# Layer-0 projections of K, V and Q as single fp32 products, with movable statistics and products, in a two-layer transformer kernel

**Profile.** The page is one execution under the profiler, slowest core; times in us unless marked ns, Lnnn a source line. Parts: engine busy times, 40 slices in busy tenths (PEclk is TensorE's granted clock), DMA queues, the critical chain, the costliest instruction groups (busy, mean ns, idle before and its releaser), DMA issues.

```text
span 261.4 us, 6384 instructions; the slowest of 8 cores (257.9 to 261.4 us)
## 1 busy us (share of the span) xinstructions
PE 235.8 (90%) x2343; PEld 174.0 (67%) x2343; DVE 200.1 (77%) x426; ACT 142.9 (55%) x285; POOL 139.9 (54%) x162
## 2 busy tenths in 40 slices
PE   8987658799998998899999998999899979999993
PEld 6736325556776685666867786787675777888782
DVE  2379998799999998899989957867632647778882
ACT  3572864537886476782477747754654304544230
POOL 2407863978857798778972746122215883511210
PEclk9999776999999999999999999999999979999999
DMA  7991335762272214425230000000000000000001
GB/s 143 270 260 30 90 79 136 171 168 64 65 183 62 63 27 105 114 45 120 72 91 4 3 3 0 3 0 4 1 0 3 0 0 3 1 1 3 0 5 38
DMA packets 13656, 15.86 MB, mean 61 GB/s; under 512 B 2982, under 2 KB 8626, under 8 KB 13626
## 3 DMA queue, kind: packets, MB, share of 16 engines
q1 hardware_dynamic: 13466, 15.39, 24.2%
q10 hardware_dynamic: 160, 0.07, 0.1%
HBM read 8.85 MB, written 0.31 MB: 35 GB/s over the span
## 4 chain that ended last, share of the span: by engine, by line
PE 40%; DVE 22%; issue 11%; DVEq 10%; DMA 6%; POOL 4%; SPq 3%; ACT 3%; POOLq 0%; ACTq 0%
PE ps_s L627 11%; DVE nmx L1030 6%; DVE rcs L1016 5%; DMA table<-in_wmod 4%; PE ps_m L703 4%; DVEq L1043 4%; PE ps_s L586 3%; DVEq L993 3%; PE ps_m L645 3%; PE ps_m L659 2%; DVE v_lo L1023 2%; POOL k L1240 2%; DMA k<-rcs 2%; DVE p_lo L359 2%; PE ps_m L621 2%
## 5 line engine op out<-in xcount | busy, mean ns | idle before, releaser
L359 POOL TENSOR_TENSOR p_lo<-probs 128x512 f16<-128x512 f32 x48 | 50.9, 1080 | 18.3 <-ACT probs L822 18.3
L627 PE MATMUL ps_s<-blank 128*128 128x256 f16 x377 | 46.8, 273 | 0.0
L822 ACT ACTIVATE probs<-ps_s 128x1024 f32<-128x1024 f32 x32 | 32.7, 1023 | 17.1 <-PE ps_s L586 16.9
L1030 DVE TENSOR_REDUCE nmx<-ps_m 128x2 f32<-128x1024 f32 x32 | 38.2, 1218 | 3.9 <-PE ps_m L557 3.8
L627 PEld LDWEIGHTS ps_s<-blank 128*128 128x128 f16 x377 | 36.6, 98 | 5.5 <-issue 0.8
L634 PE MATMUL ps_m<-blank 128*128 128x256 f16 x158 | 25.1, 307 | 8.9 <-DVE rcs L1016 4.9
L586 PE MATMUL ps_s<-q,k 64*128 64x256 f32 x256 | 32.9, 376 | 0.0
L1016 DVE TENSOR_TENSOR rcs<-ps_m,cossin 128x1024 f32<-128x1024 f32 x24 | 28.1, 1216 | 3.3 <-DMA k<-rcs 1.9
L375 POOL TENSOR_TENSOR rcs<-rcs 128x512 f32<-128x512 f32 x21 | 27.3, 1314 | 4.6 <-DVE rcs L1016 4.5
L634 PEld LDWEIGHTS ps_m<-blank 128*128 128x128 f16 x158 | 15.5, 110 | 19.0 <-DVE rcs L1016 6.0
L586 PEld LDWEIGHTS ps_s<-q,k 64*128 64x128 f32 x256 | 24.6, 188 | 3.1
(11 more groups left out here) (224 smaller groups left out, 525.9 us busy)
## 6 DMA issues: line engine op xcount, KB each, us to landing
k<-rcs SPq DMA_DIRECT2D x64, 64.0 KB, 2.0
x_all<-in_x SPq DMA_DIRECT2D x8, 256.0 KB, 5.7
q<-rcs SPq DMA_DIRECT2D x32, 64.0 KB, 2.1
table<-modulation SPq DMA_DIRECT2D x8, 256.0 KB, 4.6
probs<-in_wq SPq DMA_DIRECT2D x1, 512.0 KB, 11.1
cossin<-in_cossin SPq DMA_DIRECT2D x1, 512.0 KB, 12.2
wo<-in_wo SPq DMA_DIRECT2D x1, 512.0 KB, 13.1
table<-in_wmod SPq DMA_DIRECT2D x1, 384.0 KB, 10.2
```

What stands on the lines that cost most here:

```text
L359: return engine.tensor_tensor(lo, p, p.bitcast(BF16)[:, 1:2 * L:2], ALU.subtract)
L627: nc.tensor.matmul(ps_s[:, 0, 0:256], blank[:, 0:128], blank[:], start=True, stop=True)
L822: nc.scalar.activation(probs[:, s0:s0 + 2, 2 * u:2 * u + 2, :].rearrange("p r k c -> p r (k c)"), ps_s[:], ACT.Exp, scale=DH0 ** -0.5).the ...
L1030: nc.vector.tensor_reduce(nmx[:, b % 2, jj, :, m], banks(j), axis=X, op=ALU.max, negate=True).then_inc(emptied(j), 1)
```

**Starting point.**

| | before |
|---|---|
| median of 3 runs | 263.65 us (263.40 to 263.86) |
| profiled execution | 263.15 us |
| its span, slowest core | 261.4 us |
| spans of the 8 cores | 257.9 to 261.4 us |
| busy: TensorE / VectorE / ScalarE / GpSimd | 235.8 / 200.1 / 142.9 / 139.9 us |

**Computes.**

```python
h = _layernorm(x, axis=-1) * (1 + ca) + sa           # x: 8 x 512 x 128
q = (h @ Wq).reshape(B, L, 16, 64)
k = (h @ Wk).reshape(B, L, 4, 64)
v = (h @ Wv).reshape(B, L, 4, 64)
q = q * cos + _rotate_half(q) * sin
k = k * cos + _rotate_half(k) * sin
attn = softmax(einsum('bqkgd,bskd->bkgqs', qg, k) * DH ** -0.5)
x = x + ga * (einsum('bkgqs,bskd->bqkgd', attn, v) @ Wo)
x = x + gb * ffn(layernorm(x) ...)                   # FP4 quantized x and weights
# layer 1: attention over the 8 batches at one position, 16 heads of 8; then an FFN alike
```

**Patch.** K, V and Q are each one fp32 product per output tile, with fp32 weights loaded straight into their own tiles. The second write of hT, the remainders HL and WS and the scale of 1024 are gone, and hT has two buffers. Statistics may be taken by ScalarE (Copy and Square with accumulation), and those of batches 2, 3, 4 and 7 are. The late products SP, PP and FQ may run on VectorE, and SP.0, PP.0, PP.3, FQ.0.3, FQ.1.1 and FQ.1.3 do. The order of all lists is new; blank products J go from 158 to 123, of which 43 and 10 stand behind the steps of about 60 us on, and JS from 377 to 380.

```diff
-    nc.tensor.matmul(outs, w_hi, x_hi, start=True, stop=False)
-    nc.tensor.matmul(outs, w_hi, x_lo, start=False, stop=False)
-    return nc.tensor.matmul(outs, w_lo, x_hi, start=False, stop=True)
...
 elif kind == "K":
-    wait_done(pe, "HL", b)
+    wait_emptied(pe, ("HT", b))
...
-        last = projections(banks(j)[:, i, :], (wkv_hi[:, 0, cols], wkv_lo[:, 0, cols]),
-                           (hT_hi[:, b % 2, :], hT_lo[:, b % 2, :]))
+        last = nc.tensor.matmul(banks(j)[:, i, :], wkv[:, 0, i * 128:(i + 1) * 128], hT[:, b % 2, :],
+                                start=True, stop=True)
 elif kind == "V":
...
+        last = nc.tensor.matmul(banks(j)[:, k // 2, k % 2 * 256:(k % 2 + 1) * 256],
+                                hT[:, b % 2, k * 128:(k + 1) * 128], wkv[:, 1, :], start=True, stop=True)
 elif kind == "Q":
...
+        last = nc.tensor.matmul(banks(j)[:, i, :].rearrange("p (b q e) -> p b q e", b=2, q=4)[:, :, p, :],
+                                wq[:, cols], hT[:, :, 0:OWN], start=True, stop=True)
...
 # ScalarE
-    nc.scalar.activation(hT_hi[:, b % 2, :], bank(j), ACT.Identity, bias=..., scale=...)
-    nc.scalar.activation(hT[:], bank(j), ACT.Identity, bias=...,
+    nc.scalar.activation(hT[:, b % 2, :], bank(j), ACT.Identity, bias=...,
...
+elif kind == "LS":
+    act.wait_ge(ld_xs[b], 16)
+    from_below(act, ln_x, b - 1)
+    nc.scalar.drain()
+    for k in range(KT):
+        nc.scalar.activation(junk[:, k, :], x_all[:, b % XB, k, :], ACT.Copy, scale=-1.0 / D,
+                             accum_out=mv[:, b % 2, k, 0:1])
+    nc.scalar.drain()
+    for k in range(KT):
+        last = nc.scalar.activation(junk[:, k, :], x_all[:, b % XB, k, :], ACT.Square, bias=mv[:, b % 2, k, 0:1],
+                                    accum_out=mv[:, b % 2, k, 1:2])
+    nc.scalar.drain().then_inc(did["stat", "ACT"], 1)
...
 # early(): remainder of hT
-    if kind == "HL":
-        engine.tensor_tensor(hT_lo[:, b % 2, :], hT[:], hT_hi[:, b % 2, :], ALU.subtract).then_inc(signal, 1)
 # VectorE
-elif kind == "WS":
-    nc.vector.scalar_tensor_tensor(out=lo, in0=whole, scalar=WSCALE, in1=hi, op0=ALU.mult,
-                                   op1=ALU.subtract).then_inc(w_lo_ok, 1)
+elif kind in LATE_KINDS:
+    nc.vector.drain()
+    late_product(dve, nc.vector, kind, a)
```

More of the change, by code:

```diff
@@ L33 @@
 SHIFT = 1024.0
-WSCALE = 1024.0
 H1, DH1 = 16, 8
@@ L137 @@
 }
-EARLY_KINDS = ("HL", "KS", "QS")
-SHARED_KINDS = EARLY_KINDS + ("L",)
+EARLY_KINDS = ("KS", "QS")
+LATE_KINDS = ("SP", "PP", "FQ")
+SHARED_KINDS = EARLY_KINDS + ("L",) + LATE_KINDS
 MOVING_KINDS = ("KD", "QD")
+STAT_KINDS = ("LS",)
 def latest(*counts):
@@ L165, in program @@
     assert [s for s in order["DVE"] if s[0] in ("K", "Q")] == list(rope)
-    kinds = {"HL": "hT_lo", "KS": "rope", "QS": "rope", "L": "lo"}
+    kinds = {"KS": "rope", "QS": "rope", "L": "lo", "LS": "stat", "SP": "s_mul", "PP": "p_mul", "FQ": "f_q2"}
     rounded = [s for s in order["ACT"] if s[0] in ("KH", "QH")]
-    shared = {(kind, e): [s for s in order[e] if kinds.get(s[0]) == kind] for kind in kinds.values() for e in ("DVE", "POOL")}
+    shared = {(kind, e): [s for s in order[e] if kinds.get(s[0]) == kind] for kind in sorted(set(kinds.values())) for e in ("DVE", "POOL", "ACT")}
     with ExitStack() as ex:
@@ L185, in program @@
         cossin = sb("cossin", [128, 2, L])
-        wq16 = sb("wq16", [D, 2, H0 * DH0], FP16)
-        wq_hi, wq_lo = wq16[:, 0, :], wq16[:, 1, :]
-        wkv_hi, wkv_lo = sb("wkv_hi", [D, 2, KV0 * DH0], FP16), sb("wkv_lo", [D, 2, KV0 * DH0], FP16)
+        wq, wkv = sb("wq", [D, H0 * DH0]), sb("wkv", [D, 2, KV0 * DH0])
         wo = sb("wo", [128, PAIRS, D])
@@ L207, in program @@
         xhat = sb("xhat", [128, KT, D])
-        hT = sb("hT", [D, L])
-        hT_hi, hT_lo = sb("hT_hi", [D, 2, L], FP16), sb("hT_lo", [D, 2, L], FP16)
+        hT = sb("hT", [D, 2, L])
         rcs = sb("rcs", [128, 2, 2, 2, L])
@@ L222, in program @@
         yg = sb("yg", [128, D])
-        raw = probs[:].rearrange("p a k c -> p (a k c)")
-        wq_raw = raw[:, 0:1024]
-        wkv_raw = raw[:, 2048:2560].rearrange("p (s n) -> p s n", s=2)
         flat = table[:].rearrange("p n l j d -> p (n l j d)")
@@ L231, in program @@
         sgn, mag = (flat[0:B, k:k + 2 * D].rearrange("p (u d) -> p u d", u=2) for k in (24 * D, 26 * D))
-        f_mv, f_rs, junk = sb("f_mv", [128, NT, 2]), sb("f_rs", [128, NT, 2]), sb("junk", [128, D])
+        f_mv, f_rs, junk = sb("f_mv", [128, NT, 2]), sb("f_rs", [128, NT, 2]), sb("junk", [128, KT, D])
         f_s1, f_s2 = sb("f_s1", [128, NT, 2, KB]), sb("f_s2", [128, NT, 2, IB])
@@ L284, in program @@
         ld_xs = [sem(f"ld_x{b}") for b in range(B)]
-        ready, silu_ok, modT1_ok, modT_ok, mod8_ok, mod_out, w_hi_ok, w_lo_ok, picked_ok, pick_ok, blank_ok = (
-            sem(n) for n in "ready silu_ok modT1_ok modT_ok mod8_ok mod_out w_hi_ok w_lo_ok picked_ok pick_ok blank_ok".split())
-        ln_stat, ln_rstd, ln_x = (sem(n) for n in "ln_stat ln_rstd ln_x".split())
+        ready, silu_ok, modT1_ok, modT_ok, mod8_ok, mod_out, picked_ok, pick_ok, blank_ok = (
+            sem(n) for n in "ready silu_ok modT1_ok modT_ok mod8_ok mod_out picked_ok pick_ok blank_ok".split())
+        ln_rstd, ln_x = (sem(n) for n in "ln_rstd ln_x".split())
         full, free = [sem("full0"), sem("full1")], [sem("free0"), sem("free1")]
@@ L292, in program @@
         q_in = [[sem(f"q_in{u}_{m}") for m in range(2)] for u in range(2)]
-        did = {(kind, e): sem(f"{kind}_{e}") for kind in ("hT_lo", "rope", "lo") for e in ("DVE", "POOL")}
+        did = {(kind, e): sem(f"{kind}_{e}") for kind in ("rope", "lo", "s_mul", "p_mul", "f_q2") for e in ("DVE", "POOL")}
+        did |= {("stat", e): sem(f"stat_{e}") for e in ("DVE", "ACT")}
         v_hi_ok, mx16_ok, s_done, exp_done, o_done, on_done = (
@@ L297, in program @@
         wq_r, wq_c, wq_n, wq_q = (sem(n) for n in "wq_r wq_c wq_n wq_q".split())
-        f_agg, f_rstd, f_r1_ok, f_c1_ok, f_q1_ok, f_sig_ok, f_r2_ok, f_c2_ok, f_n2_ok, f_q2_ok, f_done, stored = (
-            sem(n) for n in ("f_agg f_rstd f_r1_ok f_c1_ok f_q1_ok f_sig_ok f_r2_ok f_c2_ok f_n2_ok f_q2_ok f_done "
+        f_agg, f_rstd, f_r1_ok, f_c1_ok, f_q1_ok, f_sig_ok, f_r2_ok, f_c2_ok, f_n2_ok, f_done, stored = (
+            sem(n) for n in ("f_agg f_rstd f_r1_ok f_c1_ok f_q1_ok f_sig_ok f_r2_ok f_c2_ok f_n2_ok f_done "
                              "stored").split())
@@ L302, in program @@
             sem(n) for n in "l_agg l_rstd h1_ok gw_ok gm_ok w_g_ok b_ok b_hi_ok b_lo_ok b_moved".split())
-        proj_ok, sig1_ok, s_mul, s_red, score_ok, prob_ok, p_mul, on1_ok, y1_ok = (
-            sem(n) for n in "proj_ok sig1_ok s_mul s_red score_ok prob_ok p_mul on1_ok y1_ok".split())
+        proj_ok, sig1_ok, s_red, score_ok, prob_ok, on1_ok, y1_ok = (
+            sem(n) for n in "proj_ok sig1_ok s_red score_ok prob_ok on1_ok y1_ok".split())
         pg_ok = sem("pg_ok")
@@ L340, in place @@
             kind = kinds[step[0]]
-            e = "DVE" if step in shared[kind, "DVE"] else "POOL"
+            e = next(e for e in ("DVE", "POOL", "ACT") if step in shared[kind, e])
             return did[kind, e], shared[kind, e].index(step) + 1
@@ L365, in early @@
             signal = place((kind,) + a)[0]
-            if kind == "HL":
-                b = a[0]
-                wait_emptied(eng, ("HT", b))
-                engine.tensor_tensor(hT_lo[:, b % 2, :], hT[:], hT_hi[:, b % 2, :], ALU.subtract).then_inc(signal, 1)
-                return
             u, i = a
@@ L394, in shuffled, with late_product @@
                                       turned.rearrange("p (b c) -> p b c", b=2)).then_inc(q_in[u % 2][m], 16)
+        def late_product(eng, engine, kind, a):
+            signal = place((kind,) + a)[0]
+            if kind == "SP":
+                u = a[0]
+                n, s0, s1 = SCORE_PARTS[u]
+                eng.wait_ge(proj_ok, max(s1 // 2, n + 1))
+                from_below(eng, s_red, u - 1)
+                if u < 2:
+                    eng.wait_ge(o_done, KV0 * B)
+                engine.tensor_tensor(s_prod[:, u % 2, s0:s1, :], qg[:, n:n + 1, 0:D].to_broadcast([128, s1 - s0, D]),
+                                     kv[:, s0:s1, 0:D], ALU.mult).then_inc(signal, 1)
+            elif kind == "PP":
+                n = a[0]
+                eng.wait_ge(prob_ok, n + 1)
+                heads = "p s (h d) -> p s h d"
+                engine.tensor_tensor(p_prod[:, n % NW, :, 0:D].rearrange(heads, d=DH1),
+                                     p_prod[:, n % NW, :, D:D + H1].unsqueeze(3).to_broadcast([128, B, H1, DH1]),
+                                     kv[:, :, D:2 * D].rearrange(heads, d=DH1), ALU.mult).then_inc(signal, 1)
+            else:
+                f, n = a
+                u = ffn_set(f, n)
+                eng.wait_ge(f_n2_ok, NT * f + n + 1)
```

(129 more changed lines are left out.)

**Predicted.** VectorE leads from 20 to 60 us, TensorE and VectorE are nearly full to 160 us, then single chains decide. Gains of 0.5, 2.5 and 2 us less 1 us lost make 4 us less: 259.5 us, range 255 to 265 us.

**After the run.** The edit saved 1.6% of the run time.

| | before | after |
|---|---|---|
| median | 263.54 us (4 runs) | 259.49 us (4 runs, 258.48 to 259.90) |
| ratio | | 0.9839, 95% interval 0.9807 to 0.9871 |
| profiled execution, span of its slowest core | 263.15 us, 261.4 us | 258.48 us, 256.2 us |
| busy: TensorE / VectorE / ScalarE / GpSimd | 235.8 / 200.1 / 142.9 / 139.9 us | 236.6 / 193.2 / 147.7 / 123.8 us |

The change makes the kernel 1.6% faster, 4.05 us between the medians.

A forecast was written before the change was run, and what follows sets the result against it.

The forecast's parts named there:

- The start, 0.5 us gained: Kernel start, before 20 us: predicted to become 0.5 us shorter.
- 20 to 60 us, 2.5 us gained: From 20 to 60 us, where VectorE's statistics and rope steps lead the waits: predicted 2.5 us gained.
- the 9 us of work that the prediction gave it: VectorE loses four batches' statistics, sequencer waits, weight and hT remainders: some 9 us, half of it before 60 us.
- priced in one breath with the remainder at 1.38 us: Between transpose and projection: ScalarE's second fp16 write of hT and GpSimd's remainder, 1.38 us each, leave the latency.
- 60 to 160 us, 1 us lost: From 60 to 160 us, with TensorE and VectorE both nearly full: predicted 1 us lost.
- The two terms, about 5 us against 3.5: After 60 us: eleven longer fp32 steps add about 5 us of TensorE, fewer blank products take off 3.5 us.
- 33 blank products fewer against them, 3.5 us: After 60 us on TensorE: 33 blank products of 0.11 us fewer, credited with 3.5 us against the longer projections.
- The tail, 2 us gained: Tail: one score and one probability product move from GpSimd's chain to VectorE, predicted to give 2 us back.
- The way to the other side, 267 us by TensorE's pace: TensorE alone paces 40 to 160 us, added 8 to 10 us paid but for blanks: 267 us; slower given 0.20.

**Why the prediction was right.**

The prediction of 259.5 us, range 255 to 265, met 259.49 us. The direction and the kind of each stage's change were right, the exact hit is luck: one argument was worth a third of what it was credited with, two terms were off by 1 to 2 us in opposite directions, and part of the gain came through TensorE's clock, which the prediction did not reckon with.

**The main cause.** The fp32 products themselves are a loss in time: with them alone, in the old order and with 43 blank products fewer, the kernel took 265.87 us, 2.5 us more than before (ratio 1.0096). The gain comes from what was moved and reordered around them. Putting the six late products back on GpSimd costs the changed kernel 2.3 us (261.83 us), and putting four batches' statistics back on VectorE costs 1.4 us (260.94 us; 1.8 us by the ratios to before). These two moves together are about as large as the whole gain of 4.05 us. From +2.5 to -4.05 us are 6.6 us, so about 2.5 to 3 us are left for the new order of all lists, the few blank products between and the clock; that rest is by subtraction, as if the parts added up, and was not run alone. With the remainders put back by hand into the new order, TensorE waited up to 4.2 us for one and the kernel took 274.81 us, part of it clock; so this order does not carry them, but whether an order made for the old products would have won as much is open.

**The start, 0.5 us gained.** Right in kind and too small: the first rope product starts 0.6 us earlier as the median of the cores (19.7 to 19.1 us), but the load that the first modulation product waits for landed about 0.3 us later in the profile after. From that product to the first rope product it was 7.4 to 7.7 us on the eight cores and is 6.6 us, and 6.8 us with the fp32 products alone. So 1.0 us is gained, most of it by the products and the steps that they make needless. The slowest cores of the two profiles show 20.90 and 18.43 us, and 1.6 us of that difference is the time at which the load landed.

**20 to 60 us, 2.5 us gained.** The direction was right, and the size too high as far as the landmarks tell: from the first rope product to the first exponential at about 45 us it was 25.8 us and is 24.3, and taken core by core the median gain is only 0.7 us (25.6 to 24.9). VectorE was rightly seen as the leader there, and it did lose the 9 us of work that the prediction gave it over the attention stage (134.3 to 125.2 us busy up to 160 us, slowest cores). One batch's statistics ahead of a rope product hold it for 2.6 us, 1.19 us of that the wait for an empty engine, and with them back the lead at the first exponential is 0.6 us smaller. What the prediction left out is the clock: in this stage TensorE was at its lower level for 7 or 10 us on every core before, and for none to 3.4 us on seven of eight cores after. Three cores without any took 24.1 us here, four with 3.4 us 24.9 to 25.0 us. Cores with 7 us took 25.6 to 25.7 us before and 25.6 us after, the same. So the gain of this stage goes with the clock; which of the two brings the other, the clock or TensorE's shorter waits for VectorE, no run separates. The second write of hT, priced in one breath with the remainder at 1.38 us, took 0.77 us.

**60 to 160 us, 1 us lost.** The two terms, about 5 us against 3.5, give 1.5 us, written down as 1, and the sum was off by about 1.5 us: from the first to the last exponential 0.5 us are gained, 119.3 to 118.8 us by the landmarks. The added TensorE work after 60 us was well sized at about 5 us: twelve steps fall there, not eleven, and from the start of a K step to the start of the next step it is 1.72 us where it was 1.30. With three bf16 products at about the old cost in their place this stretch took 114.6 us, so 4.2 us are paid in it, and with the products alone in the old order it took 122.8 us, 3.5 us more than before. TensorE's pace was thus nearly in full charge here. The statistics that left VectorE gave back 1.5 us (120.3 us with them back), and the rest is the new order and the fewer blanks.

**33 blank products fewer against them, 3.5 us.** This is the argument that failed. Taking 43 blank products, 4.6 us, out of the old order with the fp32 products made the stretch from the first to the last exponential 1.5 us shorter (122.8 to 121.3 us), a third of their own time. At that rate 33 of them are worth about 1.2 us, an estimate, and not 3.5. Most of them stood where TensorE would have waited anyway. At the end of the kernel even that was not seen, 262.6 us on the median core with and without them; in the profile of the kernel without them six of eight cores lost about 2 us to the lower clock at 214 us. The missing 2.3 us must have been won by the moved statistics and the new order, of which only the 1.5 us of the statistics are shown.

**The tail, 2 us gained.** The mechanism is shown: from the last K and V projection of layer 1 to the first sum over probabilities 7.9 us become 5.9 us, and with the products back on GpSimd it is 7.8 us again. The first probability product takes 1.23 us on VectorE and took 2.11 us on GpSimd, with TensorE waiting 2.00 us for it. The page "GPSIMD Engine Reference" of the Trainium skill, section "Elementwise — side-by-side cycle accounting", has an addition of two fp32 tensors of 2,048 columns take 1.96 times as long on GpSimd as on VectorE; here, with 1,024 columns, the ratio is 1.7. That the 2 us are still there at the end is in part luck. Counted to the end of the kernel, the tail took 56.4 to 56.8 us on the three cores of before whose clock did not fall at 210 us, 58.5 to 59.0 us on the five where it did, and 55.9 to 56.0 us on all cores after. Against a core at full clock only 0.5 us is gained, since the new order of the tail loses 1.5 us elsewhere (57.9 to 58.0 us with the products back on GpSimd); against the slowest cores, which set the time and whose clock did fall, it is 2.6 to 3 us.

**The way to the other side, 267 us by TensorE's pace.** Its mechanism held where it was said to, from the first to the last exponential, at 4.2 us of about 5.5. It did not set the time, because it left out the 1.0 us won at the start, the statistics and the new order. With the fp32 products and no moves the kernel took 265.87 us, and this way, which counts on 2 us from the tail, would have had it at 269 us.

**What to carry to other kernels.**

A change that adds time to the fullest engine can still win, if what it takes away lets other steps move, but the two parts should be priced apart: here +2.5 us for the products, and -6.6 us for the moves, the order and the clock. Don't credit removed filler in full against new work; ask what the engine waits for where the filler stands, and price the removal in its own stage: here 1.5 us of 4.6 came back there, and a later stretch at the lower clock hid it at the end. Look at the granted clock of each core by stage before a gain is put down to a shorter wait. And compare landmarks as medians over all cores before a difference between two slowest cores is explained: a load that landed 1.6 us earlier on one of them was no part of the change.

**What the runs showed of the hardware.**

- A GpSimd product nearly stands still while VectorE works on a like one beside it. Timelines of the two engines after, where the first score product runs on VectorE and the next two on GpSimd:

```profile
197.20 0.96 DVE L396 TENSOR_TENSOR k<-qg,rcs 128x768 f32<-128x768 f32 x1 [0.96 <-ACTq L910]
...
197.24 2.58 POOL L396 TENSOR_TENSOR k<-qg,rcs 128x768 f32<-128x768 f32 x1 [2.78 <-ACTq L910]
...
199.79 1.80 POOL L396 TENSOR_TENSOR k<-qg,rcs 128x768 f32<-128x768 f32 x1
```

  and the group with all of them on GpSimd, in the kernel with the six late products put back there:

```profile
L396 POOL TENSOR_TENSOR k<-qg,rcs 128x768 f32<-128x768 f32 x3 | 5.3, 1804 | 2.8 <-ACTq L910 2.8
```

  The product beside VectorE's takes 2.58 us, on all eight cores, and the next one 1.80 us, as it does with nothing like it on VectorE: 0.78 us lost to a VectorE product of 0.96 us. A VectorE sum over one input ran beside the second (0.95 us from 199.86 us) and cost it nothing. The page "GPSIMD Engine Reference" of the Trainium skill, section "Specifications", says that GpSimd shares its way to SBUF with VectorE and meets contention by VectorE instructions with two SBUF inputs; the VectorE product is of that kind, and the trace agrees. The two score products together still end sooner than before: 2.6 us after the first starts, and not 3.6.
- TensorE's clock fell to its lower level at 210 us behind a wait of 2.00 us, on five cores of eight in one execution, and those cores took 2 us longer from there to the end (50.6 to 51.1 us from the first sum on, against 48.5 to 48.9). The same wait left it at its upper level on all eight cores in the kernel with the fp32 products alone, so the wait does not decide it by itself.
- Statistics of one tile of 128 columns on ScalarE cost 0.297 and 0.390 us for the two passes, and each has a separate accumulator read of 0.187 us: 1.06 us a tile, 4.2 us a batch. On VectorE they are 0.281 and 0.157 us, and 0.31 us of busy time a tile, as they overlap. ScalarE had the room: with them it was busy for 8.22 us from 20 to 30 us and for 7.73 us from 30 to 40 us.
- A product of upper halves read as bf16 with a step of two elements runs nearly as fast as one of packed fp16: 24 products of 128 columns took 1.58 us from the first start to the last end, against 1.50 us for 24 packed fp16 ones before, and twelve of 256 columns 1.52 us against 1.47.
